# A causal row maximum taken by a scan on VectorE, with the tokens laid out from last to first

**Profiler page.** The page is one execution under the profiler, slowest core; times in us unless marked ns, Lnnn a source line. Parts: engine busy times, 40 slices in busy tenths (PEclk is TensorE's granted clock), DMA queues, the critical chain, the costliest instruction groups (busy, mean ns, idle before and its releaser), DMA issues.

```text
span 1049.3 us, 30429 instructions
## 1 busy us (share of the span) xinstructions
PE 989.8 (94%) x12228; PEld 655.0 (62%) x12228; DVE 729.1 (69%) x1749; ACT 600.0 (57%) x835; POOL 332.7 (32%) x621
## 2 busy tenths in 40 slices
PE   3759799999999999999999999999999999999998
PEld 1436556757666665756766665766666575665565
DVE  3345778686877768686776868687777868666543
ACT  1324567566484747558474756748474765846444
POOL 6234362234224223323423232422422332131000
PEclk9976899999999999999999999999999999999999
DMA  5114041303121130402122040312113040202000
GB/s 164 31 51 111 19 110 29 111 19 99 38 73 50 46 93 19 110 29 74 50 65 73 24 115 19 94 44 70 53 41 97 20 111 13 63 12 62 12 12 11
DMA packets 68419, 61.33 MB, mean 58 GB/s; under 512 B 13109, under 2 KB 63925, under 8 KB 68149
## 3 DMA queue, kind: packets, MB, share of 16 engines
q1 hardware_dynamic: 68280, 59.39, 20.4%
HBM read 8.79 MB, written 4.19 MB: 12 GB/s over the span
## 4 chain that ended last, share of the span: by engine, by line
PE 85%; DVE 6%; ACT 5%; issue 3%; SPq 1%; DMA 0%; POOL 0%; DVEq 0%; ACTq 0%; POOLq 0%
PE psum L936 13%; PE psum L1031 11%; PE psum L1038 10%; PE psum L1050 10%; PE psum L923 6%; PE psum L907 6%; PE psum L887 5%; PE psum L874 4%; PE psum L973 3%; PE psum L991 3%; PE psum L979 3%; PE psum L1044 2%; PE psum L997 2%; PE psum L954 2%; ACT L589 2%
## 5 line engine op out<-in xcount | busy, mean ns | idle before, releaser
L695 DVE TENSOR_REDUCE nmaxS<-psum 128x8 f32<-128x1024 f32 x128 | 151.8, 1219 | 41.7 <-PE psum L887 41.4
L535 ACT ACTIVATE prob_x<-psum 77x1024 f32<-77x1024 f32 x128 | 125.3, 1017 | 54.1 <-PE psum L923 54.1
L1050 PE MATMUL psum<-xfT,lw 128*128 128x512 f32 x288 | 141.2, 609 | 1.7 <-ACT xfT L586 1.7
L535 ACT ACTIVATE prob_s<-psum 128x1024 f32<-128x1024 f32 x128 | 124.3, 1024 | 4.1 <-PE psum L887 3.9
L695 DVE TENSOR_REDUCE nmaxX<-psum 128x8 f32<-128x616 f32 x128 | 97.1, 794 | 34.0 <-PE psum L907 30.6
L1031 PE MATMUL psum<-lw,act_e 128*128 128x96 f32 x768 | 95.7, 278 | 0.0
L1031 PEld LDWEIGHTS psum<-lw,act_e 128*128 128x128 f32 x768 | 89.7, 192 | 6.1 <-issue 4.2
L856 DVE SCALAR_TENSOR_TENSOR fin<-psum,wts,fin 128x96 f32<-128x96 f32 x256 | 62.9, 309 | 35.4 <-PE psum L1031 33.2
L543 ACT ACTIVATE hx<-psum,b1e 128x512 f32<-128x512 f32 x32 | 22.0, 687 | 108.3 <-PE psum L973 108.3
L1050 PEld LDWEIGHTS psum<-xfT,lw 128*128 128x128 f32 x288 | 49.6, 189 | 45.8 <-issue 38.3
L887 PE MATMUL psum<-cw 64*64 64x256 bf16 x1024 | 77.8, 294 | 0.0
(11 more groups left out here) (164 smaller groups left out, 1973.9 us busy)
## 6 DMA issues: line engine op xcount, KB each, us to landing
stackTXq<-hiXq SPq DMA_DIRECT2D x48, 128.0 KB, 2.4
stackTSk<-hiSk SPq DMA_DIRECT2D x48, 128.0 KB, 2.5
stackTSq<-hiSq SPq DMA_DIRECT2D x48, 128.0 KB, 2.5
x_in<-x_rows SPq DMA_DIRECT2D x16, 256.0 KB, 3.1
stackTXq<-midXq SPq DMA_DIRECT2D x32, 128.0 KB, 2.4
stackTSk<-midSk SPq DMA_DIRECT2D x32, 128.0 KB, 2.8
stackTSq<-midSq SPq DMA_DIRECT2D x32, 128.0 KB, 2.4
result<-fin SPq DMA_DIRECT2D x16, 256.0 KB, 2.0
```

The lines of the kernel that those rows point to most:

```text
L535: sc.activation(prob[stage][0:n, b % 2, u, :], src[0:n, :], ACT.Exp, scale=SCALE).then_inc(taken[stage, step], 1)
L695: dve.tensor_reduce(nmax[stage][:, b, :, 4 * u:4 * u + 4], src.rearrange("n (p c) -> n p c", p=2)[:, :, 0:4 * n] .rearrange("n p (i m) -> ...
L1050: ins = pe.matmul(dst[:, c * GT:(c + 1) * GT], w[:, c * P:(c + 1) * P], xfT[:], start=True, stop=True)
```

**Old kernel.**

| | before |
|---|---|
| median of two runs | 1051.44 us |
| profiled execution, its own time | 1051.16 us |
| span of its profile | 1049.3 us |
| TensorE matmul (PE) busy | 989.8 us, 94% |
| VectorE (DVE) busy | 729.1 us, 69% |
| ScalarE (ACT) busy | 600.0 us, 57% |
| GpSimd (POOL) busy | 332.7 us, 32% |
| chain that ended last | PE 85%, DVE 6%, ACT 5%, issue 3% |

**Reference program.**

```python
scores = jnp.einsum('bhqd,bhkd->bhqk', q, k) * HD ** (-0.5)
causal = jnp.tril(jnp.ones((T, T), bool))
scores = jnp.where(causal[None, None], scores, -jnp.inf)
attn = jax.nn.softmax(scores, axis=-1)
ao = jnp.einsum('bhqk,bhkd->bqhd', attn, v) ...
```

**Modification.** The tokens are stored from last to first, in the input and the output. A query's allowed keys are then those at its own position and behind it. The first pass of S no longer adds the mask of the diagonal blocks. Instead VectorE runs a scan along the keys with the state max(state + reset, score), where the reset is -1e30 at the query's own key and 0 elsewhere; the state at a head's last key is that row's maximum over the allowed keys. The scan writes all 1024 states of a unit to SBUF, and a small instruction for each batch picks the 16 ends and negates them. The second pass keeps its mask, turned round. The values' rows shrink from 80 to 64 columns, and ORDER is another.

```diff
-VROW = 80
+VROW = 64
...
+        resets = sb("resets", [P, 8, TOKENS], BF16)
+        largest = sb("largest", [P, UNITS, 1024])
...
+            sc.activation(resets[:], e_("ident").unsqueeze(1).broadcast_to([P, 8, TOKENS]), ACT.Copy, scale=-1e30
+                          ).then_inc(resets_ready, 1)
...
+                elif (stage, kind) == ("S", "s1"):
+                    _, b, u = step
+                    if now.first():
+                        dve.wait_ge(resets_ready, 1)
+                    if b or now.had():
+                        dve.wait_ge(sems["s_mx"], now.at("s_mx", b))
+                    dve.tensor_tensor_scan(out=largest[:, u, :], data0=resets[:].rearrange("n k m -> n (k m)"),
+                                           data1=src, initial=0.0, op0=ALU.add, op1=ALU.max
+                                           ).then_inc(taken[stage, step], 1)
+                    if u == UNITS - 1:
+                        for own in ((kind, b, n) for n in range(UNITS)):
+                            dve.wait_ge(taken[stage, own], now.use(stage, own))
+                        ends = largest[:].rearrange("n u (p i m) -> n p u i m", p=2, i=4)[:, :, :, :, TOKENS - 1]
+                        dve.tensor_scalar(nmax[stage][:, b].rearrange("n p (u i) -> n p u i", u=UNITS), ends, -1.0, None,
+                                          ALU.mult).then_inc(sems["s_mx"], 1)
...
                             ins = pe.matmul(dst[:, p * 512 + i * keys:p * 512 + (i + 1) * keys],
                                             q[r:r + BOUND, j, b * P:(b + 1) * P], k[r:r + BOUND, j, b * keys:(b + 1) * keys],
-                                            start=stage == "X" or i == 0, stop=stage == "X", skip_group_check=True)
-                    if stage == "S":
-                        ins = hide(dst, "later_key")
+                                            start=True, stop=True)
...
-                                                v_nat[stage][0:keys, b * PAIRS + 4 * u + i, 32 * p:32 * p + 32],
+                                                v_nat[stage][0:keys, b * PAIRS + 4 * u + i, 24 * p:24 * p + 32],
...
-        "x_rows": np.ascontiguousarray(a["x"].transpose(1, 0, 2).reshape(128, -1)),
+        "x_rows": np.ascontiguousarray(a["x"].transpose(1, 0, 2)[::-1].reshape(128, -1)),
...
-    return np.ascontiguousarray(got.reshape(128, BATCHES, DIM).transpose(1, 0, 2))
+    return np.ascontiguousarray(got.reshape(128, BATCHES, DIM)[::-1].transpose(1, 0, 2))
```

The new ORDER is of the same kind as the one before; of VectorE's list, the part around the first pass of S reads:

```diff
-        X.r.q S.s1.0.0+2 S.s1.0.1+2 M.e0.out+4 M.e2.out+4 M.e1.out+4 S.s1.1.0+2 S.s1.1.1+2 S.s1.2.0+2 S.fin+3""",
...
+        S.wo+5 S.s1.0.0+4 S.s1.0.1+4 X.r.q+2 M.e0.out+6 S.s1.1.0+4 M.e2.out+6 M.e1.out+6 S.s1.1.1+4 S.s1.2.0+4 S.fin+5
```

More of the change, by code:

```diff
@@ L58 @@
         ("e3_down", 128), ("e3_up", 256), ("e3_out", 2 * KEPT)]
-CONSTS = [("ident", 128), ("half_ident", HALF), ("later_key", 4 * HALF), ("later_row", 4 * HALF)]
+CONSTS = [("ident", 128), ("half_ident", HALF), ("later_row", 4 * HALF)]
 def columns(parts):
@@ L73 @@
     "PE": """
[L74 to L78, removed]
@@ L79 @@
-        X.s1.1.1+1@1 X.s1.2.0+1@6 X.s1.2.1+1@4 S.qk.0+2@0 S.qk.1+2@2 X.s1.3.0+1@0 X.s1.3.1+1@3 M.e2.l2+4@6 X.nmT+1@4
-        M.e3.up+4@1 M.e1.w2+4@4 S.s2.0.0+3@6 S.s2.0.1+3@0 S.s2.1.0+3@2 X.xk@6 S.s2.1.1+3@4 S.pv.0+3@7 S.s2.2.0+3@0
-        S.s2.2.1+3@2 S.pv.1+3@5 S.s2.3.0+3@0 X.s2.0.0+1@2 S.tk+2@4 S.tq+2@7 X.s2.0.1+1@0 S.s2.3.1+3@5""",
+        M.e0.up+5@6 X.pv.2+2@2 X.pv.3+2@4 X.xnT+1@3 S.wo+4@0 S.s1.0.0+3@5 X.xq+1@7 S.s1.0.1+3@3 M.e2.l3+5@1
+        M.e0.out+5@6 S.s1.1.0+3@1 M.e2.out+5@0 S.xfT+4@3 M.e1.out+5@7 S.s1.1.1+3@4 X.w1.0+2@6 S.v+3@7 S.s1.2.0+3@0
@@ new lines @@
+        X.w1.1+2@2 X.xv+1@3 X.w2+2@4 M.e2.l1+4@5 X.s1.0.0+1@2 S.s1.2.1+3@0 M.e1.w1+4@3 S.s1.3.0+3@5 M.e3.down+4@2
+        S.s1.3.1+3@0 S.hT+2@7 S.gate+4@6 X.s1.0.1+1@2 X.s1.1.0+1@4 X.s1.1.1+1@0 S.qk.0+2@7 X.s1.2.0+1@2 S.qk.1+2@6
+        S.nmT+3@5 X.s1.2.1+1@0 X.s1.3.0+1@4 X.s1.3.1+1@6 M.e2.l2+4@2 X.nmT+1@1 M.e3.up+4@4 S.s2.0.0+3@2 S.s2.0.1+3@0
+        M.e1.w2+4@6 X.xk@5 S.s2.1.0+3@3 S.s2.1.1+3@0 S.pv.0+3@7 S.tk+2@2 S.tq+2@6 S.s2.2.0+3@3 S.s2.2.1+3@0 S.pv.1+3@7
+        S.s2.3.0+3@2 S.s2.3.1+3@4 X.s2.0.0+1@0 M.e3.out+4@7 X.s2.0.1+1@4 S.pv.2+3@6 X.s2.1.0+1@0 X.s2.1.1+1@2
@@ L82 @@
+        X.s2.2.0+1@4 X.pv.0+1@7 S.pv.3+3@1 X.s2.2.1+1@6 X.s2.3.0+1@2 X.pv.1+1@0 X.s2.3.1+1@4""",
     "ACT": """
[L83 to L86, removed]
+        M.e3.down+4 S.hT+2 S.qk.0+2 S.nmT+3 S.qk.1+2 S.sq+2 X.nmT+1 M.e2.l2+4 M.e3.up+4 S.s2.0.0+3 S.s2.0.1+3
@@ L87 @@
+        S.s2.1.0+3 X.hi.k S.s2.1.1+3 S.hi.k+2 S.hi.q+2 S.s2.2.0+3 S.ge+4 S.s2.2.1+3 S.s2.3.0+3 S.s2.3.1+3 X.s2.0.0+1
+        X.s2.0.1+1 X.s2.1.0+1 X.s2.1.1+1 X.s2.2.0+1 X.s2.2.1+1 X.s2.3.0+1 X.s2.3.1+1 M.e0.up+4 X.xnT X.hi.q S.ss+3
+        M.e2.l3+4 X.w1.0+1 S.xfT+3 X.w1.1+1 X.xv S.v+2 M.e2.l1+3 M.e1.w1+3""",
     "DVE": """
-        X.w2+2 S.ln+2 X.s1.0.0+1 S.s1.2.1+3 S.s1.3.0+3 S.s1.3.1+3 S.gate+4 S.nm+3 X.s1.0.1+1 X.s1.1.0+1 X.s1.1.1+1
-        X.s1.2.0+1 X.s1.2.1+1 S.g1+4 X.s1.3.0+1 X.s1.3.1+1 X.nm+1 S.qkn+2 M.e1.w2+4 X.ln X.r.k S.pv.0+3 S.pv.1+3
@@ L90 @@
-        S.g2+4 S.r.k+2 S.pv.2+3 S.r.q+2 S.pv.3+3 X.pv.0+1 S.at+3 X.pv.1+1 M.e3.out+4 X.pv.2+1 S.wo+3 X.pv.3+1 X.at+1
-        X.r.q S.s1.0.0+2 S.s1.0.1+2 M.e0.out+4 M.e2.out+4 M.e1.out+4 S.s1.1.0+2 S.s1.1.1+2 S.s1.2.0+2 S.fin+3""",
+        X.r.k+2 S.r.q+4 S.pv.1+5 S.g2+6 M.e3.out+6 S.pv.2+5 X.pv.0+3 S.pv.3+5 S.at+5 X.pv.1+3 X.pv.2+3 X.pv.3+3 X.at+3
+        S.wo+5 S.s1.0.0+4 S.s1.0.1+4 X.r.q+2 M.e0.out+6 S.s1.1.0+4 M.e2.out+6 M.e1.out+6 S.s1.1.1+4 S.s1.2.0+4 S.fin+5
+        X.w2+3 S.ln+3 X.s1.0.0+2 S.s1.2.1+4 S.s1.3.0+4 S.s1.3.1+4 X.s1.0.1+2 S.gate+5 S.nm+4 X.s1.1.0+2 X.s1.1.1+2
@@ L92 @@
+        X.s1.2.0+2 X.s1.2.1+2 X.s1.3.0+2 X.s1.3.1+2 X.nm+2 S.qkn+3 M.e1.w2+5 X.ln+1 S.g1+5 S.pv.0+4 S.r.k+3""",
     "POOL": """
-        S.lo.k+3 S.lo.q+3 X.lo.k+1 S.xf+4 X.lo.q+1 S.xl+3 X.xb+1 S.hn+2 X.xn""",
+        X.xn X.lo.k S.xf+3 X.lo.q S.xl+2 S.hn+1 X.xb S.lo.k+1 S.lo.q+1""",
     "SP": """
-        X.putm.q+1 M.store+5 S.nmD+3 X.load X.nmD+1 S.puth.k+2 S.puth.q+2 S.putm.k+2 S.putm.q+2 X.puth.k X.puth.q
-        X.putm.k""",
+        S.putm.k+3 S.putm.q+3 X.puth.k+1 X.putm.k+1 X.puth.q+1 X.putm.q+1 M.store+5 S.nmD+3 X.load X.nmD+1 S.puth.k+2
@@ L97 @@
+        S.puth.q+2""",
 }
@@ L129 @@
        "s_ln": 8, "s_hs": 8, "s_hn": 4, "s_xl": 4, "s_sq": 1, "s_qn": 13, "s_hi": 2, "s_mid": 2, "s_lo": 2,
-       "s_pq": 96, "s_pk": 96, "s_nm": 2, "s_nd": 64, "s_at": 3, "s_ss": 4, "s_r3": 2,
+       "s_pq": 96, "s_pk": 96, "s_nm": 2, "s_mx": 4, "s_nd": 64, "s_at": 3, "s_ss": 4, "s_r3": 2,
        "s_xf": 4, "s_F": 1, "s_g": 21, "s_ge": 1, "store": 16}
@@ L225, in gated_block @@
         b1_ready = ctx.enter_context(nc.semaphore("b1_ready"))
+        resets_ready = ctx.enter_context(nc.semaphore("resets_ready"))
         qk_ready = ctx.enter_context(nc.semaphore("qk_ready"))
@@ L388, in values @@
             def values(s):
-                return [(v_nat[s][:], 0.0)] + [(v_nat[s][:, :, one:one + 1], 1.0) for one in (16, 49)]
+                return [(v_nat[s][:], 0.0)] + [(v_nat[s][:, :, one:one + 1], 1.0) for one in (16, 41)]
             fill(0, (half[:], -0.5), *values("X"))
@@ L691, in emit @@
                     ins.then_inc(taken[stage, (fills,)], 1)
+                elif (stage, kind) == ("S", "s1"):
[13 more added lines that the diff above has]
+                                          ALU.mult).then_inc(sems["s_mx"], 1)
                 elif kind == "s1":
                     _, b, u = step
-                    n = CTX if stage == "X" else TOKENS
                     dve.tensor_reduce(nmax[stage][:, b, :, 4 * u:4 * u + 4],
-                                      src.rearrange("n (p c) -> n p c", p=2)[:, :, 0:4 * n]
+                                      src.rearrange("n (p c) -> n p c", p=2)[:, :, 0:4 * CTX]
                                       .rearrange("n p (i m) -> n p i m", i=4), AX_X, ALU.max,
@@ L699, in emit @@
                 elif kind == "nm":
-                    last = ("s1", GB - 1, UNITS - 1)
-                    dve.wait_ge(taken[stage, last], now.use(stage, last))
+                    if stage == "S":
+                        dve.wait_ge(sems["s_mx"], now.at("s_mx", 4))
+                    else:
+                        last = ("s1", GB - 1, UNITS - 1)
+                        dve.wait_ge(taken[stage, last], now.use(stage, last))
                     if now.apart(stage, ("nmT",)):
@@ L879, in after, with hide @@
                     pe.wait_ge(taken[source], now.use(*source))
-            def hide(dst, name):
+            def hide(dst):
                 for c in range(2):
@@ L887, in hide @@
                         ins = pe.matmul(heads[:, :, HALF * c:HALF * (c + 1)], half16[r:r + HALF, :],
-                                        c_(name)[r:r + HALF, :], start=False, stop=True, skip_group_check=True)
+                                        c_("later_row")[r:r + HALF, :], start=False, stop=True, skip_group_check=True)
```

(8 more changed lines are left out.)

**Predicted.** TensorE was taken to set the pace, busy 398.84 of 400 us in the steady stretch. 1051 us less 29 us for the mask's matmuls gives 1022, some 8 us given back makes 1030 us, 8 times in 10 between 1014 and 1062.

**Outcome.** The edit cost 7.6% of the run time.

The changed kernel takes 1132.03 us, the median of two runs (1131.35 to 1132.70), against 1051.44 us: a ratio of 1.0757 (95% interval 1.0731 to 1.0783). The profiled execution took 1132.70 us, its span is 1130.8 us.

A forecast was written before the change was run, and what follows sets the result against it.

The forecast's parts named there:

- The mask's matmuls: First pass of S on TensorE: leaving out four mask matmuls for each of 128 units saves 0.23 us each, 29 us.
- The scan's duration: VectorE's 128 first-pass reductions of 1219 ns become scans of up to 2.4 us; VectorE goes from 729 to 744-900 us.
- I expect this to give back some 8 us.: Fixed-order TensorE and VectorE share eight PSUM banks, freed later by longer scans; this and VectorE's waits cost some 8 us.
- The rival that was named: Steady stretch: scans take two passes or more, VectorE sets 62 to 64 us a group, about 1080 us; slower given 0.17.

**Why the prediction was wrong.**

The prediction was 1030 us (1014 to 1062), a little faster; the measured time is 1132 us, 7.6% slower than before. Its terms, one by one:

- **The mask's matmuls.** TensorE sets the pace, so matmuls that are left out come off the end: 128 times 0.23 us, 29 us. The sign held, and two thirds of the size came: with the old order, the old reduction and these matmuls left out, the kernel took 1031.9 us (ratio 0.9816), about 20 us less. Between the first and the twelfth store TensorE's busy time did fall as priced, by 22 us, but 5 us of new waits came there, and the fill (up to the first store of a result) and the drain (behind the twelfth) became only 2 us shorter. Put back into the changed kernel, they cost about 17 us.
- **The scan's duration.** It was put between one pass of 1.2 us and two of 2.4 us, which takes VectorE's busy time to between 744 and 900 us. It took 2273 ns, and VectorE is busy 879.6 us. This held. The Trainium skill (DVE: opcode table, instruction layouts, handler registers and perf-mode slots, "Datapath and trigger behaviour") says that the built-in scan runs at half throughput; the trace agrees, with 2273 ns against 1219 ns for a reduction over the same 1024 elements.
- **"I expect this to give back some 8 us."** This is the step that failed. The 8 us were the price of VectorE's longer work and of banks that come free later, and no row gave them; the scan and the new order together give back 100 us, from 1032 to 1132 us. The prediction compared the sums of TensorE and VectorE, about 60 and 56 us a group, and took what is over as room. In the stretch where a group's first-pass scores are taken, VectorE is busy 30.8 of 32.3 us, and a scan also holds the PSUM banks that TensorE wants back. With the scan under the old order TensorE waits some 47 us for scans in eleven groups, at 66.9 us a group, and the kernel took 1170 us in a single run: 138 us for the scan alone.
- **The new order was not priced at all.** It avoids most waits for scans, and with the scan it is 38 us better than the old one. But it has waits of its own: with the scan replaced by the old reduction it still took 1116 us, where the old order took 1032 us: 84 us for the order alone. It puts the transposes of the self-attention's normalized input so few matmuls behind the step that starts its chain over VectorE and GpSimd that TensorE waits for GpSimd about 1.5 us in each group. With that chain 1.9 us shorter and the old reduction, 1116 us became 1078 us.
- **The rival that was named**, VectorE setting the pace at 62 to 64 us a group and about 1080 us, had the interval (63.1 us), in part by luck. With the GpSimd chain shortened TensorE does wait for scans and the interval is still 62.9 us; but in the changed kernel it waits for GpSimd, VectorE is idle 13% of the steady stretch, and the old reduction under the new order leaves 62.8 us. The slower fill and drain, 25 and 24 us, were in no forecast; together they are more than the 33 us of the steady stretch.

The main cause of the measured outcome is that the change, its scan and its new order together, sets TensorE waiting: over the span it is idle 133.6 us instead of 59.5 us, which is 74 of the 81 us that were lost. Between the first and the twelfth store, where it had no waits before, it pauses in every group, 39 us in eleven groups, and after some of the pauses its granted clock falls: its 8053 matmuls there keep it busy 655 us, against 643 us at a granted clock of 1.00 in the kernel with a shorter GpSimd chain and the old reduction. At the place that costs most there are two reasons at once, the GpSimd chain that makes the normalized input and the scans. With the chain shortened alone the kernel took 1123 us, with the scan undone alone 1116 us, with both 1078 us.

So of the 100 us above the kernel with the old order, the old reduction and the mask's matmuls left out, about 54 belong to this pair: the chain alone gives back 9 of them, the scan alone 16, and the other 29 come only when both are undone. About 46 remain in the new order's other parts. Those 46 are, by the stores of the kernel with both undone, about 17 us more fill (first result at 220.6 instead of 203.7 us), 19 us in the steady stretch (60.2 instead of 58.5 us a group, where its waits for two PSUM banks, 0.8 us and 0.5 us a group, and for ScalarE, 0.2 us, are 1.5 us a group against 0.4), and 9 us of drain. Why fill and drain grow was not tried by itself and stays open; in the changed kernel TensorE is idle 65 us in the fill and 29 us in the drain, before 46 us and 11 us, and they run at a granted clock of 0.84 and 0.94, before at 0.90 and 0.99. Nor was the shorter chain tried under the old order, where, with the old reduction, the wait for the normalized input is only 2.8 us in eleven groups, or the transposes moved back within the new one.

The Trainium skill (Perfetto Trace Analysis, "Optimization Strategy") advises finding the gaps on the limiting engine and making what they wait for complete sooner. The runs agree only when all that ends at one gap is moved: with the awaited chain 1.9 us shorter, TensorE's wait turned from 16.8 us on GpSimd into 14.7 us on the scans.

**What to carry to other kernels.**

Where engines run fixed lists and share PSUM banks, compare them by the stretch, not by the sum: VectorE at 87% over the steady stretch was at 95% where the scans lie. A change that comes with a new order is two changes; price the order by itself, by asking for each long chain over other engines how much work the limiting engine still has while it runs. And when a wait is taken away and the time hardly moves, look at what the engine waits for next at the same place: two waits that end together each look cheap alone, 9 and 16 us here, and cost 54 us together.

**What the runs showed that was not expected.**

- TensorE's clock fell after the pauses in some groups and not in others. With the old reduction under the new order six of the eleven intervals between stores are 61.8 us; the other five, 63.3 to 64.9 us, are those in which the granted clock fell, and are together 11 us longer for it. With the GpSimd chain shortened as well, the clock is at 1.00 and every one of the eleven is 60.2 us.
- The scan is very even: the 128 of the changed kernel lie between 2248 and 2289 ns, with one source in PSUM and one in SBUF.
